# Two cross-attention layers and two mixtures of experts: the order of TensorE's work in the routing stage

**Trace summary.** One profiled execution on the slowest core, in us unless ns is written; L12 is line 12 of the kernel. 1 busy time (PEld: TensorE's weight loads), 2 busy tenths in 40 slices (PEclk: granted clock), 3 DMA queues, 4 the chain that ended last, 5 costly groups with the idle time before them and its releaser, 6 DMA issues. The chain is left out here.

```text
span 679.5 us, 14214 instructions
## 1 busy us (share of the span) xinstructions
PE 617.1 (91%) x4611; PEld 488.2 (72%) x4612; DVE 387.4 (57%) x1087; ACT 315.3 (46%) x864; POOL 144.8 (21%) x159
## 2 busy tenths in 40 slices
PE   3888989997889899999999999989999997899897
PEld 1456666774745799999999896658888886535675
DVE  3477887887242222222222223758898875498666
ACT  1675666664221122222222223469999983465100
POOL 2252333302044460000000006620100020082000
PEclk9999999999699999999999999989999997899899
DMA  7172222024922159786955516876698810300000
GB/s 219 51 201 55 76 66 56 23 70 159 397 96 68 53 190 274 216 247 202 320 179 178 179 31 185 263 199 121 133 173 164 164 41 1 122 21 0 15 20 21
DMA packets 63628, 89.16 MB, mean 131 GB/s; under 512 B 18889, under 2 KB 56058, under 8 KB 63322
## 3 DMA queue, kind: packets, MB, share of 16 engines
q1 hardware_dynamic: 51576, 56.95, 30.7%
q10 hardware_dynamic: 8194, 20.79, 9.7%
q0 software_dynamic: 3808, 10.78, 5.7%
HBM read 67.49 MB, written 17.94 MB: 126 GB/s over the span
## 5 line engine op out<-in xcount | busy, mean ns | idle before, releaser
L1030 PEld LDWEIGHTS bank<-xgT,w 128*128 128x128 f32 x1008 | 115.3, 192 | 9.0 <-issue 8.3
L1030 PE MATMUL bank<-xgT,w 128*128 128x128 f32 x1008 | 116.6, 276 | 5.5 <-issue 5.4
L986 ACT ACTIVATE gel_e<-bank,b 128x128 f32<-128x128 f32 x126 | 39.5, 364 | 136.6 <-PE bank L1030 136.6
L1006 DVE SCALAR_TENSOR_TENSOR act_e<-bank,b,gel_e 128x128 f32<-128x128 f32 x126 | 38.4, 347 | 96.5 <-ACT gel_e L986 96.5
L1269 ACT ACTIVATE ys<-xn,least 112x375 f32<-112x375 f32 x128 | 76.6, 602 | 1.2 <-DVE least L1351 0.8
L1351 DVE CUSTOM_DVE_ANT_0 xn<-bank,bias 112x375 f32<-112x375 f32 x128 | 65.5, 545 | 13.1 <-PE bank L1478 11.7
L540 DVE TENSOR_TENSOR attn<-attn,keep 125x448 f32<-125x448 f32 x96 | 63.7, 724 | 11.3 <-ACT attn L510 11.0
L1485 PE MATMUL bank<-const,ys 112*125 112x112 f32 x384 | 62.6, 273 | 0.1
L1485 PEld LDWEIGHTS bank<-const,ys 112*125 112x125 f32 x384 | 60.8, 192 | 1.6 <-issue 0.6
L510 ACT ACTIVATE attn<-bank 125x448 f32<-125x448 f32 x96 | 45.2, 545 | 30.6 <-PE bank L638 30.4
L1038 PE MATMUL bank<-w,act_e 128*128 128x256 f32 x252 | 57.9, 379 | 0.0
(11 more groups left out here) (251 smaller groups left out, 1012.4 us busy)
## 6 DMA issues: line engine op xcount, KB each, us to landing
w<-in_L_ffn_We ACTq DMA_DIRECT2D x10, 1536.0 KB, 6.8
w<-in_L_ffn_We SPq DMA_DIRECT2D x12, 768.0 KB, 6.8
ks<-keys SPq DMA_DIRECT2D x24, 375.0 KB, 6.3
ctxT<-in_ctxT SPq DMA_DIRECT2D x16, 375.0 KB, 3.9
keys<-halves SPq DMA_DIRECT2D x8, 750.0 KB, 6.0
xg<-zeros SPq DMA_DIRECT2D x7, 512.0 KB, 10.3
qd<-queries SPq DMA_DIRECT2D x60, 56.0 KB, 7.3
w<-in_L_ffn_We SPq DMA_DIRECT2D x2, 1536.0 KB, 9.0
```

What stands on the lines that cost most here:

```text
L986: ins = act.activation(gel[:, c, i, :], m.bank[c][:, (2 + i) * SLOT:(3 + i) * SLOT], ACT.Gelu, bias=m.b1[:, u, HM + 2 * c + i:HM + 2 * c + ...
L1006: ins = dve.scalar_tensor_tensor(out=act_e[:, 2 * c + i, :], in0=m.bank[c][:, i * SLOT:(i + 1) * SLOT], scalar=m.b1[:, u, 2 * c + i:2 * c ...
L1030: mm = pe.matmul(m.bank[c][:, i * SLOT:(i + 1) * SLOT], m.w1[:, u, k, part * 128:(part + 1) * 128], m.xgT[:, k, :], start=k == 0, stop=k = ...
```

**Timings so far.**

- time, median of 3 runs: 682.03 us (678.5 to 682.45)
- the profiled execution's own time: 681.17 us
- its span: 679.5 us
- TensorE matmuls busy: 617.1 us, 91%
- VectorE busy: 387.4 us, 57%
- ScalarE busy: 315.3 us, 46%
- routing stage, first to last TensorE product: 160.23 to 228.34 us
- first product of the expert stage: 231.03 us
- positions ready on VectorE: 192.55 us
- 16 scatter instructions on GpSimd: 193.48 to 213.11 us

**Computes.**

```python
x = x + tanh(g_xattn[0]) * silu_attention(layernorm(x), ctx, mask)
# feed-forward block of layer 0, on n = layernorm(x), 896 rows
ys = geglu(n @ Ws1 + bs1) @ Ws2 + bs2                  # shared, hidden width 512
logits = (n @ Wr + br) / 1.5                           # 12 experts
top_val, top_idx = top_k(logits, 2)
w = softmax(top_val)
yr = sum over the two experts e: w_e * (geglu(n @ We1[e] + be1[e]) @ We2[e] + be2[e])
x = x + tanh(g_ffn[0]) * (ys + yr)
# layer 1: kh = ctx @ Wk.T, vh = ctx @ Wv.T, softmax attention, then a second gated mixture
```

**Change tried.** Four things move. The second context's value products go ahead of the transposes, with their first part in bank 6 and the second in bank 2; its key products keep their place behind the router logits. The first strip is made before the count products, and VectorE's part of it stands ahead of the positions, the second strip's part right behind them. The output products of the first four sequences wait for the first four strips only. The zero fill is issued between the weights of expert 0 and of expert 1.

```diff
--- before.py
+++ after.py
@@ -715,17 +715,19 @@
         h_done, gelu_done, act_done, y_done, y_copied = (sem(n) for n in
             ("sh_done", "sgelu_done", "sact_done", "sy_done", "sy_copied"))
 
+        banks1 = [m.bank[i] for i in (6, 2, 4, 5)]
+
         with nc.Block() as block:
             @block.sync
             def _(sp):
-                for e in range(2):
-                    load_expert_first(sp, d, m, e, e)
-                    load_expert_rest(sp, d, m, e, e)
-
+                load_expert_first(sp, d, m, 0, 0)
+                load_expert_rest(sp, d, m, 0, 0)
                 sp.wait_ge(zero_done, 1)
                 xz = xg_d[0:XROWS * SLOT, :].rearrange("(c p r) n -> c p (r n)", p=SLOT, r=ZR)
                 for c in range(XROWS // ZR):
                     sp.dma_start(xz[c], zeros[:]).then_inc(zero_out, 16)
+                load_expert_first(sp, d, m, 1, 1)
+                load_expert_rest(sp, d, m, 1, 1)
                 for b in range(2):
                     store_keys(sp, m, b)
 
@@ -751,7 +753,7 @@
                 deviations(act, m, row_mv, row_dev)
                 copy_context(act, m, 0, m.bank[2:6])
                 copy_turned(act, m, m.bank[0:2], turned, turned_copied)
-                copy_context(act, m, 1, m.bank[2:6])
+                copy_context(act, m, 1, banks1)
                 act.wait_ge(gap_done, 1)
                 act.activation(ex[:], gap[:], ACT.Exp).then_inc(ex_done, 1)
                 for n in range(2 * SM):
@@ -770,6 +772,12 @@
                     ins.then_inc(step, 1)
                     count[0] += 1
                     dve.wait_ge(step, count[0])
+
+                def hidden_rows(n):
+                    dve.wait_ge(gelu_done, n + 1)
+                    dve.scalar_tensor_tensor(out=act_s[:, n % SM, (n // SM) * 4 * S:(n // SM + 1) * 4 * S],
+                                             in0=m.bank[2 + 2 * (n % 2)][:, 0:4 * S], scalar=bs1[:, n % SM:n % SM + 1],
+                                             in1=gel[:, n % 2, :], op0=ALU.add, op1=ALU.mult).then_inc(act_done, 1)
 
                 dve.tensor_copy(trib[:], m.const[:S, C_TRI:C_TRI + S]).then_inc(both_done, 1)
                 dve.memset(onesb[:], 1.0).then_inc(both_done, 1)
@@ -793,13 +801,14 @@
                     then(dve.tensor_tensor(hot[:, c, :, :], spread_over(m.const[:S, C_IOTA:C_IOTA + E0], 1, B),
                                            spread_over(topf[:, :, c], 2, E0), ALU.is_equal))
                 dve.tensor_tensor(both[:], hot[:, 0, :, :], hot[:, 1, :, :], ALU.add).then_inc(both_done, 1)
-                low_context(dve, m, 1, m.bank[2:6])
+                low_context(dve, m, 1, banks1)
 
                 dve.wait_ge(ex_done, 1)
                 then(dve.tensor_scalar(den[:], ex[:], 1.0, None, ALU.add))
                 then(dve.reciprocal(wts[:, 0, :], den[:]))
                 then(dve.tensor_tensor(wts[:, 1, :], ex[:], wts[:, 0, :], ALU.mult))
 
+                hidden_rows(0)
                 dve.wait_ge(count_done, 1)
                 for t in range(B):
                     then(dve.tensor_tensor(run[:, t + 1, :], m.bank[6][:, t * E0:(t + 1) * E0], run[:, t, :], ALU.add))
@@ -820,6 +829,7 @@
                 then(dve.tensor_tensor(picked[:], hot[:], spread_over(base[:], 1, 2), ALU.mult))
                 then(dve.tensor_reduce(posf[:], picked[:], AX.X, ALU.add))
                 dve.tensor_copy(pos[:], posf[:]).then_inc(pos_done, 1)
+                hidden_rows(1)
                 then(dve.tensor_copy(m.first_tile[:, 0:E0], start[0:1, :]))
                 then(dve.tensor_copy(m.first_tile[:, E0:E0 + 1], end[0:1, E0 - 1:E0]))
                 then(dve.tensor_scalar(m.first_tile[:, E0 + 1:E0 + 2], end[0:1, E0 - 1:E0], -1.0, float(ET + 1), ALU.mult, ALU.add))
@@ -827,18 +837,37 @@
                 then(dve.scalar_tensor_tensor(out=three[:], in0=end[0:1, 1::2], scalar=float(1 << 2 * TB), in1=three[:], op0=ALU.mult, op1=ALU.add))
                 then(dve.tensor_copy(m.first_tiles[:], three[:]))
 
-                for n in range(2 * SM):
-                    dve.wait_ge(gelu_done, n + 1)
-                    dve.scalar_tensor_tensor(out=act_s[:, n % SM, (n // SM) * 4 * S:(n // SM + 1) * 4 * S],
-                                             in0=m.bank[2 + 2 * (n % 2)][:, 0:4 * S], scalar=bs1[:, n % SM:n % SM + 1],
-                                             in1=gel[:, n % 2, :], op0=ALU.add, op1=ALU.mult).then_inc(act_done, 1)
+                for n in range(2, 2 * SM):
+                    hidden_rows(n)
                 for t in range(B):
                     dve.wait_ge(y_done, t + 1)
                     dve.tensor_tensor(ys[:, t, :], m.bank[t % 2][:S, 0:D], bs2[:], ALU.add).then_inc(y_copied, 1)
 
             @block.tensor
             def _(pe):
+                def second_values():
+
+                    pe.wait_ge(m.ctx_in[1], 16)
+                    for part in range(2):
+                        if part == 1:
+                            pe.wait_ge(m.kv_copied, 1)
+                        for t in ((0, 1) if part == 0 else (2,)):
+                            for k in range(KD):
+                                mm = pe.matmul(banks1[part][:KW, (t % 2) * D:(t % 2 + 1) * D], m.ctxT[:, 1, k, t * KW:(t + 1) * KW],
+                                               m.wv1[:, k, :], start=k == 0, stop=k == KD - 1)
+                        mm.then_inc(m.kv_done, 1)
+
+                def second_keys():
+
+                    for half in range(KD):
+                        pe.wait_ge(m.kl_done, half + 1)
+                        for k in range(KD):
+                            mm = pe.matmul(banks1[2 + half][:, 0:KEYS], m.wk1[:, k, half * 128:(half + 1) * 128], m.ctxT[:, 1, k, :],
+                                           start=k == 0, stop=k == KD - 1)
+                        mm.then_inc(m.kv_done, 1)
+
                 project_context(pe, m, 0, m.bank[2:6])
+                second_values()
                 transpose_rows(pe, m, m.bank[0:2], rows_done, turned, turned_copied)
                 pe.wait_ge(turned_copied, B)
                 for t in range(B):
@@ -847,7 +876,7 @@
                                        start=k == 0, stop=k == KD - 1)
                 mm.then_inc(logit_done, 1)
 
-                project_context(pe, m, 1, m.bank[2:6])
+                second_keys()
 
                 def hidden(n):
                     above(pe, act_done, n - 1)
@@ -858,16 +887,18 @@
                                            ws1[:, k, (a * SM + part) * 128:(a * SM + part + 1) * 128],
                                            m.xT[:, k, half * 4 * S:(half + 1) * 4 * S], start=k == 0, stop=k == KD - 1)
                     mm.then_inc(h_done, 1)
+                pe.wait_ge(m.kv_copied, 4)
+                hidden(0)
                 pe.wait_ge(both_done, 4)
                 flat = both[:].rearrange("p t e -> p (t e)")
                 pe.matmul(m.bank[7][:S, 128:128 + B * E0], trib[:], flat, start=True, stop=True)
                 pe.matmul(m.bank[6][:, 0:B * E0], onesb[:], flat, start=True, stop=True).then_inc(count_done, 1)
-                pe.wait_ge(m.kv_copied, 4)
                 pe.wait_ge(m.kl_done, 2 * KD)
-                for n in range(2 * SM):
+                for n in range(1, 2 * SM):
                     hidden(n)
-                pe.wait_ge(act_done, 2 * SM)
                 for t in range(B):
+                    if t % 4 == 0:
+                        pe.wait_ge(act_done, SM * (t // 4 + 1))
                     above(pe, y_copied, t - 1)
                     for k in range(SM):
                         mm = pe.matmul(m.bank[t % 2][:S, 0:D], act_s[:, k, t * S:(t + 1) * S], ws2[:, k, :],
```

**Forecast.** TensorE was taken to bound the route stage, the router-to-scatter chain having several microseconds to spare. Terms -4.91 + 1.5 + 1.9 - 1.2 + 0.3 - 0.8 - 1.4 gave -4.6 us; forecast 677.0 us, range 672 to 681.

**Effect.** Faster: a run takes 1.1% less time than it did.

The changed kernel takes 675.35 us (median of 15 runs, 671.96 to 680.4), the kernel before 683.1 us (15 runs beside them): a ratio of 0.9887, 95% interval 0.9858 to 0.9916. That is 7.7 us less. The profiled execution took 672.67 us, with a span of 671.0 us.

The account below looks back on a forecast made before the run.

Parts of the forecast that it names:

- second context, to the first strip: Routing stage: 4.91 us of value products leave, second keys cost 1.9 us more, first strip's 1.2 us wait for low parts goes.
- strips, to the first output product: Routing stage: count products cost 0.3 us, about 1.0 of 1.8 us VectorE wait stays, 1.4 us before output products goes.
- the clock in the router products: Routing stage: clock still falls during the thin transposes, and the router products (6.15 us) keep it low.
- this course: Routing stage: added work keeps the clock up, router products halve, some 8 us are saved, 674 us.
- The transposes: Routing stage: transposes end 1.5 us later, as part of the moved value products' work fills TensorE's waits.
- The second keys: Behind the router products: they now pay for the clock's return, about 1.9 us more.
- The zero fill's place: Before the scatter: the fill was done before the positions were, so its new place is worth nothing.
- way to a slower kernel: First strip's VectorE part waits for ScalarE's tables, late scatter delays TensorE: 685 us; slower by over 1% given 0.04.

**Why the prediction was right, and which of its terms were not.**

The prediction said 677.0 us, by a sum of -4.6 us in the routing stage; the time fell by 7.7 us to 675.35. The direction, the range and the place were right, and the sum was too small: taken from the 683.1 us that the kernel before measured beside it, it gives 678.5. The prediction put 0.63 on a change within 1% and 0.33 on more; the ratio of 0.9887 is 1.1% faster, with an interval (0.8 to 1.4%) on both sides of that line. Measured from the stage's first product, with the profiles before and after, and with the router products ending where the next product begins:

| piece of the stage | before | after | difference | predicted |
|---|---|---|---|---|
| first product to the end of the transposes | 10.91 | 11.15 | +0.24 | +1.5 |
| to the end of the router products | 6.43 | 4.24 | -2.19 | 0 |
| second context, to the first strip | 8.69 | 5.14 | -3.55 | -4.2 |
| strips, to the first output product | 27.80 | 25.49 | -2.31 | -1.9 |
| output products, to the first expert product | 16.97 | 16.89 | -0.08 | 0 |
| sum | 70.80 | 62.91 | -7.89 | -4.6 |

Of the 3.3 us that the sum lacked, 2.2 are the router products and 1.3 the transposes; the strips add 0.4, and the second context takes 0.7 back.

**The main cause has two halves of about the same size: the value products' place, and three waits that the rest of the change shortens.** With the value products moved ahead and nothing else, the stage took 66.93 us, 3.87 less, and the kernel 2.7 us less; with all the rest of the change and the value products at their old place the stage took 67.08, 3.72 less, and the kernel 4.3 us less. The first half is that 4.91 us of products at half clock left the path for a gap in which TensorE had waited, less what the key products now pay, and that the clock held longer: where only the value products were moved, the router products gained 1.93 us and the second context 2.30, and the transposes ended 0.24 us later. The second half is three waits of TensorE. The first, 1.16 us for the keys' low parts (what VectorE makes of the second keys), is gone: TensorE's program held it ahead of all strips, and the first strip is now made before it. The second, 1.80 us for VectorE's part of the strips, is 0.82. The third, 1.44 us for the last strip ahead of the output products, is gone; with it alone put back it measured 1.45 us again. The first two were not undone one by one, and their share is read from the rows.

**The term that failed is the clock in the router products.** The prediction held that the thin transposes would still let the clock fall, so that the router products (the thirty-two that make the router logits) would take 6.15 us as before. In the changed kernel the clock stood at 1.00 through the transposes and fell at 173.0 us, within the router products, which took 3.94 us. In the kernel before it had fallen at 168.1 us, within the transposes; in all six traces of kernels with twelve dense products ahead of the transposes (the changed kernel, four variants of it or of the kernel before, and one with filler products there) it fell behind the transposes, within the router products. That the dense products in the gap do this, and not what left the path, is shown by the kernel before with twelve products more in the gap, whose result is not used: nothing was removed, and the router products took 3.64 us, in a stage 2.94 us shorter. With the value products of the changed kernel put back behind them, and the gap empty, they took 6.15 us. The prediction had named this course as the less likely one, with halved router products and some 8 us for the whole. They were not halved, since the clock still fell within them, and that the stage came so near to 8 us is in part the luck of this execution, as the next paragraph shows.

**How much the clock gives differs between executions.** In those six traces the router products took 3.64, 3.94, 4.21, 5.53, 5.62 and 5.91 us, 4.81 in the mean: 1.3 us below the 6.15 of both traces without dense products in the gap. The clock was low for 3.4 to 10.2 us in the six and for 13.7 us in each of the two. Four of the six have the order of the changed kernel up to the output products (two of them with the zero fill at its old place); their stages, with the 1.45 us wait taken off the two in which it was put back, are 62.91, 64.60, 64.89 and 64.76 us. Their mean is 6.5 us below the 70.80 of the kernel before, and the profiled execution, with 7.89, is the best of the four. So 6.5 us is the better estimate of what the change gives in the stage; it lies within the interval of the timed runs (5.7 to 9.7 us of 683.1). The page "TensorE: Matmul & The Clock Gate" of the Trainium skill, section "What's actually happening", says that what sets the clock is not reset when a kernel starts, so that the moment at which the clock rises varies between runs. The traces agree for the fall as well: it came 0.3 to 2.8 us after the first of the same thirty-two router products.

**The transposes were charged too much.** The prediction added 1.5 us, since the moved products take 2.75 us. The transposes ended 0.24 us later. They began 166.73 - 158.95 = 7.78 us after the stage's first product and not 5.90, but most of VectorE's rows lay ready by then, and the clock was full: the eight rows took 3.37 us, where they had taken 5.01, with a wait of 0.66 us for VectorE among them and from 168.1 us on at half clock.

**The second keys were charged too little.** They began at half clock, as predicted, and 1.9 us were put down for that. They took 5.35 us, where they had taken 2.69: 2.66 more. The first strip's products still ran partly at half clock (3.37 us against 3.17 in the trace where the clock was back before them).

**The zero fill's place is worth nothing that these runs show, as predicted.** With the fill alone put back at its old place the scatter began 0.94 us after the positions, as it does in the changed kernel (0.93). The stage was 1.69 us longer in that run, and the router products account for 1.68 of it; in another run, with the fill at its new place, they were longer still (5.91 us).

**The scatter did not become the end, but it is now close to it.** The prediction's way to a slower kernel was a late scatter, with VectorE held ahead of the positions by ScalarE's function tables. VectorE did wait there, 1.41 us for the first strip's GELU, but mostly for the strip itself: its products ended at 182.85 us, and the load of the GELU table 0.2 us later. The lines are of the changed kernel:

```profile
183.78 0.68 DVE L778 SCALAR_TENSOR_TENSOR act_s<-bank,bs,gel 128x448 f32<-128x448 f32 x1 [1.41 <-ACT gel L762]
...
211.36 0.34 SPq L915 DMA_DIRECT2D xg_rows<-xg  x1
```

```profile
xg_rows<-xg SPq DMA_DIRECT2D x1, 128.0 KB, 2.1
```

The positions come 189.19 - 158.95 = 30.24 us into the stage against 32.32, 2.1 us earlier, while TensorE turns the first slots 7.9 us earlier. The slots are asked for at 211.36 us and land 2.1 us later, some 0.1 us ahead of the turn at 213.60, which follows the fifth output product without a wait. Before, they were asked for at 214.72 and landed 2.8 us later, 5.3 us ahead of the turn at 222.78. So a further cut of TensorE's work ahead of the turn would, as these rows stand, wait for the scatter.

**What to carry to other kernels.**

A product is worth moving twice over when, as here, it leaves a stretch at half clock and fills a gap: it runs at full clock itself, and what follows the gap may keep the clock for longer. The wait that a moved product meets or leaves is read from the rows on both sides of it and from the order of waits in the program. The second context's keys lie in banks 4 and 5 and the first strip in banks 2 and 3, before and after; the strip lost its wait for the keys because it now stands ahead of that wait. A part of a gain that comes from the clock should be taken from several executions: for the router products alone, one profile here showed 2.5 us of it and another 0.2. And where two chains end in the same stage, the spare time of the other is read at the moment its data land, and read again after the change.

**What the runs showed of the hardware.**

The clock fell, in the changed kernel, while TensorE was busy for 2.00 of 2.00 us with router products of 12 columns (172 to 174 us, 0.76), and before it stayed at 0.50 through 6.15 us of them; it rose in every trace only during the wider products behind them (256 to 448 columns). A TensorE that the profile shows as fully busy can therefore still be at 1.2 GHz, and the mean clock of 0.98 over the span hides it.
